# Another front for a two-layer decoder step: fp32 scores of folded queries in row and column groups of TensorE, and a gate by the exponential itself

## The chip, the cores and the metric

One Trainium2 chip. The program runs on all 8 cores, and each takes one of the 8 batch rows with no exchange. The metric is the device time of one execution in microseconds, that of the slowest core; lower is better.

## The reference, cut to what matters

Per core: `x` is 128 tokens by 128 features, the context `ctx` 120 by 128, everything fp32. Two layers follow one another, each with attention over the context and a feed-forward part; the change concerns the first layer and the seam to the second.

```python
def attn0(ctx, q):                        # 16 heads of 8
    v = einsum('lhd,ed->lhe', ctx.reshape(-1, 16, 8), Wv)
    k = einsum('lhd,ed->lhe', ctx.reshape(-1, 16, 8), Wk)
    q = einsum('qhd,ed->qhe', q.reshape(-1, 16, 8), Wq)
    attn = softmax(einsum('qhd,khd->hqk', q, k) / sqrt(128))
    return einsum('hqk,khd->qhd', attn, v).reshape(-1, 128) @ Wo.T + bo
def moe(x):
    shared = sum of 2 experts of 64: gelu(x @ up.T) @ down.T
    gate   = softmax(x @ router.T), all but the 4 largest of 16 set to 0
    return shared + sum over experts of (gelu(x @ up_r.T) * gate_r) @ down_r.T
x = x + attn0(ctx, layernorm(x))
x = x + moe(layernorm(x))
x = x + attn1(layernorm(x), ctx, mask)    # one head of 128
x = x + fast_feedforward(layernorm(x))    # trees of 15 nodes, 16 leaves, three nets, an attention over them
```

## The kernel before, in words

Everything fits one tile of 128 partitions, so there are no loops over data; each engine has its program written out by hand in one block, and semaphores tie the engines together. An engine works its list in order. All loads are issued by SP in the order `pa` (the folded projections' weights and the transposed context), `half` (an fp16 identity and the tree), `pb` (fp32 identity, value and output weights, context), `pc` (second layer's weights, router, biases), `down0`, masks, `up0`, `leafb`, `w1`, `w2`; only `x` is issued by ScalarE (lines 215 to 225, 311).

The first attention (lines 242 to 479, 617 to 714). Weights are folded on TensorE (L621) and applied to the context (L624). The normalized `x` and the keys are each split in an fp16 part and its rest (L454, L456, L315, L460), laid side by side so that 32 rows hold a head's products of parts, and transposed by TensorE through the fp16 identity (L631, L637), evacuated (L462, L464, L320). `scores(p)` (L658) and `scoresT(p)` (L665) make four heads each in the row group p of 32 rows; VectorE reduces the negative maximum (L435), `less_max` adds it to the transposed scores by a product with the identity (L672), ScalarE takes the exponential (L335). The probabilities are again split in fp16 halves (L418, L422, L273), and `values` (L687, L688) multiplies both with the three bf16 parts of the context's values and a column of ones. VectorE sums the parts and divides (L429, L430, L478), TensorE transposes (L714), and `Y0` (L721) applies the folded output weights, centred on GpSimd.

The mixture. `xc[1]` (L492) is the centred stream, beside its mean in column 128. Its mean square (L407), GpSimd's power to -1/2 (L235), the spread of rstd over columns by a transpose (L745) and `normalize` (L414) follow; the logits (L732) go to VectorE for the largest, the shift, ScalarE's exponential, the sum and the division (L496 to L514). ScalarE then calls Gelu once on one element (L360), which brings its table load. ScalarE and VectorE centre the down weights by rows, so that the sum stays centred (`down_sums` L326, `center_down` L484, L486). `moe_up` (L740), Gelu (L366), the gate's multiply (L526) and `moe_down` (L762) end it.

The second attention's constants (aK, cB, vo, ccol) are worked out beside the mixture; the second stream, its norm, scores and output are lines 536 to 560 and 773 to 795; the last feed-forward part is lines 797 to 861 and stays as it is. `warm` (L614) is a product of zeros of 512 columns, which nothing reads.

## Time and profile before

| | us |
|---|---|
| median of the runs shown (2) | 50.86 |
| their lowest and highest | 49.79, 51.93 |
| the profiled execution's own time | 50.0 |
| its span, slowest core (of 47.0 to 48.2) | 48.2 |
| TensorE busy | 39.4 (82%) |
| VectorE busy | 28.9 (60%) |
| ScalarE busy | 22.0 (46%) |
| GpSimd busy | 17.7 (37%) |

The span runs from a core's first to its last instruction; the time of an execution also holds what lies around it. Busy shares are means over stages with different limits, so the rows below are those of a chain, of stretches and of single instructions. An fp32 matmul shows as two rows, each over the same columns, so x8 are four products. In a tile's form, 32*120 128 columns means 32 rows, 120 stationary columns and 128 moving ones.

### The profile page before, as it was taken

What the parts mean: (1) busy time and instruction counts of PE and PEld (TensorE: products, weight loads), DVE (VectorE), ACT (ScalarE), POOL (GpSimd) and SP (SyncE); (2) the same over time, 40 slices, a digit from 0 to 9 for tenths busy, and PEclk for the clock granted to TensorE, in tenths of its full rate; (3) what the DMA queues carried; (4) which work ended last, traced back from release to release, by engine and by line L of the source; (5) the groups of instructions that cost most, each with busy time, mean ns of one, the idle gap of its engine ahead of it and who ended that gap; (6) DMA issues with size and microseconds to landing.
All of it is one profiled execution on the core that took longest, in us unless ns stands there. A gap on an engine that the chain in (4) does not pass through costs nothing.

```text
span 48.2 us, 873 instructions; the slowest of 8 cores (47.0 to 48.2 us)
## 1 busy us (share of the span) xinstructions
PE 39.4 (82%) x297; PEld 29.8 (62%) x297; DVE 28.9 (60%) x80; ACT 22.0 (46%) x76; POOL 17.7 (37%) x41
## 2 busy tenths in 40 slices
PE   2997307679999992989979997999999999999500
PEld 1313107468879461847959653549989999998200
DVE  0006540559889966847999729191889979543020
ACT  0902301733447991279999920300054499503400
POOL 3000406896084960049990040008004549700000
PEclk9999995555555569999999999999999999999999
DMA  0396939926999999998100000000000000000001
GB/s 0 31 338 157 60 135 280 347 64 203 367 334 367 326 306 306 319 296 367 82 0 7 0 0 7 0 0 0 0 14 0 0 0 0 0 0 0 0 0 54
DMA packets 1867, 5.74 MB, mean 119 GB/s; under 512 B 455, under 2 KB 1095, under 8 KB 1607
## 3 DMA queue, kind: packets, MB, share of 16 engines
q1 hardware_dynamic: 1719, 5.63, 38.8%
q10 hardware_dynamic: 144, 0.07, 0.5%
q8 instruction: 2, 0.03, 0.2%
q14 instruction: 2, 0.02, 0.1%
HBM read 5.63 MB, written 0.07 MB: 118 GB/s over the span
## 4 chain that ended last, share of the span: by engine, by line
PE 64%; DMA 12%; DVE 11%; issue 4%; ACT 2%; SPq 2%; DVEq 0%
DMA pb<-in_packb 12%; PE bank L800 12%; PE bank L827 11%; PE bank L614 8%; PE bank L762 5%; PE bank L672 5%; PE bank L665 2%; PE bank L653 2%; DVE downc L486 2%; PE bank L626 2%; PE bank L658 2%; DVE negmax L435 1%; PE bank L791 1%; PE bank L784 1%; PE bank L861 1%
## 5 line engine op out<-in xcount | busy, mean ns | idle before, releaser
L614 PE MATMUL bank<-zero 128*128 128x512 f16 x24 | 9.8, 489 | 0.9 <-DVE zero L439 0.9
L307 POOL TENSOR_TENSOR hid<-biased,taken 128x512 f32<-128x512 f32 x3 | 3.9, 1293 | 4.3 <-ACT biased L387 4.3
L235 POOL TENSOR_TENSOR rstd<-ve,minushalf 128x1 f32<-128x1 f32 x3 | 1.7, 561 | 10.1 <-DVE ve L407 6.0
L387 ACT ACTIVATE biased<-bank,pc 128x128 f32<-128x128 f32 x8 | 2.3, 368 | 6.1 <-PE bank L800 6.1
L800 PE MATMUL bank<-x3nT,w_sb 128*128 128x128 f32 x32 | 4.2, 280 | 0.0
L614 PEld LDWEIGHTS bank<-zero 128*128 128x128 f16 x24 | 2.7, 120 | 2.2 <-issue 1.1
L800 PEld LDWEIGHTS bank<-x3nT,w_sb 128*128 128x128 f32 x32 | 3.8, 192 | 0.1
L827 PE MATMUL bank<-hid,w_sb 128*128 128x128 f32 x32 | 3.8, 277 | 0.0
L335 ACT ACTIVATE probT<-bank 120x512 f32<-120x512 f32 x4 | 2.4, 597 | 3.1 <-PE bank L672 3.1
L827 PEld LDWEIGHTS bank<-hid,w_sb 128*128 128x128 f32 x32 | 3.7, 192 | 0.0
L273 POOL TENSOR_TENSOR probl<-probT,probh 120x512 f16<-120x512 f32 (+1 forms) x2 | 2.2, 1100 | 2.4 <-DVE probh L418 2.4
L435 DVE TENSOR_REDUCE negmax<-bank 128x4 bf16<-128x480 f32 x4 | 2.4, 653 | 0.9 <-PE bank L658 0.9
L672 PE MATMUL bank<-half_sb,negmax 128*120 128x128 f16 x16 | 2.7, 323 | 0.3 <-DVE negmax L435 0.3
L672 PEld LDWEIGHTS bank<-half_sb,negmax 128*120 128x120 bf16 x16 | 2.1, 215 | 0.9 <-DVE negmax L435 0.5
L326 ACT ACTIVATE downc<-down_sb 128x128 f32<-128x128 f32 x9 | 2.7, 318 | 0.0
L626 PE MATMUL bank<-pb 128*128 128x128 f32 x2 | 0.8, 500 | 2.2 <-DMA pb<-in_packb 2.2
L387 ACT ACTIVATE biased<-scaled,pc 128x128 f32<-128x128 f32 x8 | 2.4, 408 | 0.0
L827 PE MATMUL bank<-w_sb,hid 128*128 128x128 f32 x16 | 2.3, 276 | 0.0
L418 DVE CAST probh<-probT 120x512 f16<-120x512 f32 x3 | 2.0, 666 | 0.4 <-ACT probT L335 0.4
L589 DVE SCALAR_TENSOR_TENSOR hid<-biased,taken 128x512 f32<-128x512 f32 x2 | 2.2, 1091 | 0.1
L800 PE MATMUL bank<-x3cT,w_sb 128*128 128x128 f32 x16 | 2.2, 281 | 0.0
L422 DVE TENSOR_TENSOR probl<-probT,probh 120x512 f16<-120x512 f32 (+1 forms) x3 | 2.2, 780 | 0.0
(206 smaller groups left out, 95.7 us busy)
## 6 DMA issues: line engine op xcount, KB each, us to landing
w_sb<-in_w SPq DMA_DIRECT2D x2, 1536.0 KB, 15.8
down_sb<-in_down SPq DMA_DIRECT2D x1, 576.0 KB, 8.2
up_sb<-in_up SPq DMA_DIRECT2D x1, 576.0 KB, 11.1
pc<-in_packc SPq DMA_DIRECT2D x1, 429.0 KB, 7.2
pb<-in_packb SPq DMA_DIRECT2D x1, 257.0 KB, 5.8
leafb_sb<-in_leafb SPq DMA_DIRECT2D x1, 192.0 KB, 10.1
pa<-in_packa SPq DMA_DIRECT2D x1, 188.0 KB, 3.0
half_sb<-in_half SPq DMA_DIRECT2D x1, 128.0 KB, 3.6
```

The costliest lines, as they stand in the source:

```text
L273: pool.tensor_tensor(probl[:, p, cols], probT[:, p, cols], probh[:, p, cols], ALU.subtract).then_inc(s_plp, 1)
L307: pool.tensor_tensor(hid[:, 4 * g:4 * g + 4, :], biased[:, 4 * g:4 * g + 4, :], taken_of(g), ALU.mult).then_inc(s_hp, 1)
L326: act.activation(downc[:, c, 0:D], down0_sb[:, c, :], ACT.Copy, accum_out=dsum[:, c:c + 1]).then_inc(s_dsum, 1)
L335: act.activation(probT[:, p, :], SCT[p][0:S2, :], ACT.Exp, scale=SCALE).then_inc(s_p, 1)
L387: last = act.activation(biased[:, k, :], src, ACT.Relu, bias=pc[:, C_B1 + k:C_B1 + k + 1])
L422: dve.tensor_tensor(probl[:, p, cols], probT[:, p, cols], probh[:, p, cols], ALU.subtract).then_inc(s_plv, 1)
L435: dve.tensor_reduce(negmax[:, p, :], SC[p][:, 0:GROUPS * S2].rearrange("t (j k) -> t j k", k=S2), AX.X, ALU.max, negate=True).then_inc(s_n ...
L614: pe.matmul(where[:, :], zero[:, :].broadcast_to([128, 128]), zero[:, :].broadcast_to([128, 512]), start=True, stop=True)
L672: last = pe.matmul(SCT[p][0:S2, j * T:(j + 1) * T], negmax[:, p, j:j + 1].broadcast_to([T, S2]), identh, start=False, stop=True, skip_grou ...
L762: return pe.matmul(Y1[:, 0:DM], src[:, c, :], downc[:, c, :], start=first, stop=last)
L800: last = pe.matmul(fup(g)[:, i * T:(i + 1) * T], w1_sb[:, c * 128:(c + 1) * 128], src[:, :], start=True, stop=True)
L827: return pe.matmul(FACC[net][:, 0:128], *((w, act) if net < 2 else (act, w)), start=start, stop=stop)
```

## The change

Weights of queries and keys are folded on the chip from one head's 8x8 weights: 8 rows of `heads` give a 128x128 product, which VectorE masks with `blocks` to its diagonal 8x8 blocks (`bd`). `x` comes transposed as well (`px`) and is centred by a product with `cen` (the identity less 1/128, made on GpSimd with `affine_select`, as are the identity and the masks). `bd` applied to it gives the folded queries `xq`, 32 rows for four heads. The context, transposed (`pk`), is multiplied by four masks (`ctxpad`), so that one fp32 product per row group j gives four heads' scores over 480 columns. These use the queries before the division by the standard deviation; the transposed scores use the normalized ones (`xqn`), and the negative maxima are multiplied by the diagonal of rstd (`diag`) in `less_max`. Probabilities stay fp32. Values and denominators are products with 32 stationary columns (`vpad`, `onepad`), each in its own column group of 32, the transposed output accumulating in one bank over the four j.

The first stream, centred, accumulates in PSUM (`X1`) from the bias product, `x` and the attention, and transposed in `XT1`; its sum of squares is a Square with accumulation on ScalarE over 129 columns (the first holds the root of 128 eps). The gate is the exponential itself where a logit is among the largest; the reciprocal of the sum multiplies the mixture's result when `x2` is formed. The Gelu call stands behind the exponential, before the copies of RB1, `ccol` and `voT`. The down weights are no longer centred; x2 gets statistics of its own (bn_stats, bn_aggr), is transposed as it is, scored through centred query weights (`aqc`), and centred and transposed by a product with `cen` (XC2). The shared expert adds into X1.

In the loads `pa` goes; `heads` and `pk` are first on SP, `px` and then `x` on ScalarE; SP waits for `px` before it issues `pb`; `pb` loses the identity (198 KB left), `pc` the bias rows (about 302 KB left), `half` its identity, and moves behind `leafb`.

The diff, cut to its core:

```diff
...
-            sp.dma_start(pa[:, :], packa).then_inc(s_pa, 16)
-            sp.dma_start(half_sb[:, :], half).then_inc(s_half, 16)
+            sp.dma_start(heads[:, :], headw).then_inc(s_wh, 16)
+            sp.dma_start(pk[:, :], packk).then_inc(s_pk, 16)
+            sp.wait_ge(s_px, 16)
             sp.dma_start(pb[:, :], packb).then_inc(s_pb, 16)
...
+            sp.dma_start(half_sb[:, :], half).then_inc(s_half, 16)
...
+            pool.memset(cen[:, 0:D], -1.0 / D).then_inc(s_cm0, 1)
+            pool.wait_ge(s_cm0, 1)
+            pool.affine_select(cen[:, 0:D], cen[:, 0:D], [[-1, D]], ALU.not_equal, 1.0 - 1.0 / D, base=0, channel_multiplier=1
+                               ).then_inc(s_cen, 1)
+            pool.memset(cen[:, D:DM], 1.0 / D).then_inc(s_cen, 1)
+            pool.memset(blocks[:, :, :], 1.0).then_inc(s_bm0, 1)
+            pool.wait_ge(s_bm0, 1)
+            pool.affine_select(blocks[:, :, :], blocks[:, :, :], [[-HD, HEADS], [0, HD]], ALU.is_ge, 0.0, base=0, channel_multiplier=1
+                               ).then_inc(s_bm0, 1)
+            pool.wait_ge(s_bm0, 2)
+            pool.affine_select(blocks[:, :, :], blocks[:, :, :], [[HD, HEADS], [0, HD]], ALU.is_ge, 0.0, base=HD - 1,
+                               channel_multiplier=-1).then_inc(s_bm, 1)
...
+            pool.memset(ident[:, :], 0.0).then_inc(s_id0, 1)
+            pool.wait_ge(s_id0, 1)
+            pool.affine_select(ident[:, :], ident[:, :], [[-1, 128]], ALU.not_equal, 1.0, base=0, channel_multiplier=1).then_inc(s_id, 1)
...
+            pool.tensor_scalar(xb[:, :], px[:, X_T:X_T + T], px[:, X_BO:X_BO + 1], None, ALU.add).then_inc(s_xb, 1)
+            pool.memset(vpad[:, :], 0.0).then_inc(s_vp, 1)
+            pool.memset(onepad[:, :], 0.0).then_inc(s_op, 1)
...
+            pool.tensor_copy(slots(vpad), pb[0:S2, B_CTX:B_CTX + D].rearrange("s (j p e) -> s j p e", p=PER, e=HD)).then_inc(s_vp, 1)
...
+            act.dma_start(px[:, :], packx).then_inc(s_px, 16)
             act.dma_start(x_sb[:, :], x).then_inc(s_x, 16)
...
+            act.wait_ge(s_xc0p, 1)
+            act.activation(xcT0[:, :], XC0[:, 0:T], ACT.Copy).then_inc(s_xc0, 1)
+            act.wait_ge(s_xqp, 1)
+            act.activation(xq[:, :], XQ[:, 0:T], ACT.Copy).then_inc(s_xq, 1)
+            act.wait_ge(s_r0, 1)
+            act.wait_ge(s_id, 1)
+            act.activation(diag[:, :], ident[:, :], ACT.Copy, scale=rstd[:, 0:1]).then_inc(s_diag, 1)
+            for j in range(GROUPS):
+                act.wait_ge(s_sT, j + 1)
+                act.activation(probT[:, j, :], SCT[j][0:S2, :], ACT.Exp, scale=SCALE).then_inc(s_p, 1)
...
+            act.wait_ge(s_maskT, 16)
+            act.activation(mscaleT[:, :], maskT_sb[:, :], ACT.Copy, scale=SCALE).then_inc(s_mT, 1)
+            act.activation(mnegT[:, :], maskT_sb[:, :], ACT.Copy, scale=-NEG, bias=NEG).then_inc(s_mT, 1)
+            act.wait_ge(s_y0, 1)
+            act.activation(square[:, :], X1[:, 0:DM], ACT.Square, scale=float(D) ** -0.5, accum_out=ve[:, 1:2]).then_inc(s_ve, 1)
+            act.activation(aqc[:, :], CTXP[:, 256:256 + D], ACT.Copy).then_inc(s_cpr, 1)
+            act.wait_ge(s_cp, 7)
+            act.activation(aK[:, :], CTXP[:, P_K:P_K + S2], ACT.Copy).then_inc(s_cpr, 1)
+            act.activation(cB[:, :], CTXP[:, P_B:P_B + S2], ACT.Copy).then_inc(s_cpr, 1)
             act.wait_ge(s_lsh, 1)
             act.activation(lexp[:, :], lshift[:, :], ACT.Exp).then_inc(s_lexp, 1)
...
+            act.wait_ge(s_tiny, 1)
             act.activation(tiny[:, 1:2], tiny[:, 0:1], ACT.Gelu)
...
+            act.wait_ge(s_xn, 1)
+            act.activation(rb1[:, :], RB1[:, 0:T], ACT.Copy).then_inc(s_rb1, 1)
+            act.wait_ge(s_mT, 2)
+            act.activation(ccol[:, :], CTXP[0:S2, P_C:P_C + 1], ACT.Identity, scale=mscaleT[:, :], bias=mnegT[:, :]
+                           ).then_inc(s_ccol, 1)
+            act.activation(voT[:, :], CTXP[:, P_V:P_V + S2], ACT.Identity, bias=pc[:, C_BO:C_BO + 1]).then_inc(s_cpr, 1)
...
+            dve.wait_ge(s_pk, 16)
+            dve.tensor_tensor(ctxpad[:, :, :], pk[:, None, CX_T:CX_T + S2].broadcast_to([D, PER, S2]),
+                              pk[:, CX_G:CX_G + PER, None].broadcast_to([D, PER, S2]), ALU.mult).then_inc(s_pad, 1)
+            dve.wait_ge(s_fold, 1)
+            dve.wait_ge(s_bm, 1)
+            dve.tensor_tensor(bd[:, :], FOLD[:, 0:D], blocks[:, :, :].rearrange("p h e -> p (h e)"), ALU.mult).then_inc(s_bd, 1)
...
+            dve.wait_ge(s_xq, 1)
+            dve.wait_ge(s_rb0, 1)
+            dve.tensor_tensor(xqn[:, :], xq[:, :], RB0[:, 0:T], ALU.mult).then_inc(s_xqn, 1)
+            for j in range(GROUPS):
+                dve.wait_ge(s_sc, j + 1)
+                dve.tensor_reduce(negmax[:, j, :], SC[j][:, 0:PER * S2].rearrange("t (p k) -> t p k", k=S2), AX.X, ALU.max,
+                                  negate=True).then_inc(s_nm, 1)
+            dve.wait_ge(s_cvop, 1)
+            dve.tensor_copy(cvoT[:, :], CVO_P[:, 0:D]).then_inc(s_cvoT, 1)
+            dve.wait_ge(s_cvop, 2)
+            dve.tensor_copy(cvoc[:, :], CVO_P[:, 128:128 + DM]).then_inc(s_cvoc, 1)
+            dve.wait_ge(s_den, 1)
+            dve.reciprocal(rden[:, :], DEN[:, 0:T]).then_inc(s_rd, 1)
+            dve.wait_ge(s_pv, 1)
+            dve.wait_ge(s_rd, 1)
+            dve.tensor_tensor(onT[:, :], O[:, 0:T], rden[:, :], ALU.mult).then_inc(s_onT, 1)
+            dve.wait_ge(s_x1T, 1)
+            dve.tensor_copy(xcT[1][:, :], XT1[:, 0:T]).then_inc(s_xcT, 1)
...
+            dve.scalar_tensor_tensor(gate[:, :, :], rest[:, :, None].broadcast_to([T, EXPERTS, SHARE]), GONE / 2,
+                                     lexp[:, :, None].broadcast_to([T, EXPERTS, SHARE]), ALU.is_lt, ALU.mult).then_inc(s_gate, 1)
...
+            dve.scalar_tensor_tensor(x2[:, :], Y1[:, 0:D], lrec[:, :], x1s[:, 0:D], ALU.mult, ALU.add).then_inc(s_xc, 1)
+            dve.wait_ge(s_xc, 1)
+            dve.bn_stats(stats2[:, :], x2[:, :]).then_inc(s_ln2, 1)
+            dve.wait_ge(s_ln2, 1)
+            dve.bn_aggr(mv2[:, :], stats2[:, :]).then_inc(s_ln2, 1)
+            dve.wait_ge(s_ln2, 2)
+            dve.tensor_scalar(ve[:, 2:3], mv2[:, 1:2], EPS, None, ALU.add).then_inc(s_ve, 1)
...
+            def scores():
+                for j in range(GROUPS):
+                    pe.matmul(SC[j][:, 0:PER * S2], xq[32 * j:32 * j + 32, :], ctxpad[32 * j:32 * j + 32, :, :].rearrange("d p k -> d (p k)"),
+                              start=True, stop=True, tile_position=(32 * j, 0)).then_inc(s_sc, 1)
+            def scoresT():
+                for p in range(PER):
+                    for j in range(GROUPS):
+                        pe.matmul(SCT[j][0:S2, p * T:(p + 1) * T], ctxpad[32 * j:32 * j + 32, p, :], xqn[32 * j:32 * j + 32, :],
+                                  start=(p == 0), stop=False, tile_position=(32 * j, 0), skip_group_check=True)
+            def less_max(j):
+                pe.wait_ge(s_nm, j + 1)
+                for p in range(PER):
+                    last = pe.matmul(SCT[j][0:S2, p * T:(p + 1) * T], negmax[:, j, p:p + 1].broadcast_to([T, S2]), diag[:, :],
+                                     start=False, stop=True, skip_group_check=True)
+                last.then_inc(s_sT, 1)
+            def sums(j, dst, pad):
+                for p in range(PER):
+                    at = 128 * j + 32 * p
+                    last = pe.matmul(dst[32 * p:32 * p + 32, 0:T], pad[:, at:at + 32], probT[:, j, p * T:(p + 1) * T],
+                                     start=(j == 0), stop=(j == GROUPS - 1), tile_position=(0, 32 * p), skip_group_check=True)
+                return last
+            def denominators(j):
...
+            pe.wait_ge(s_wh, 16)
+            pe.matmul(FOLD[:, 0:D], heads[:, 0:D], heads[:, None, D:D + HD].broadcast_to([HD, HEADS, HD]), start=True, stop=True
+                      ).then_inc(s_fold, 1)
+            warm(2, cols=128)
+            pe.wait_ge(s_px, 16)
+            pe.wait_ge(s_cen, 2)
+            pe.matmul(XC0[:, 0:T], cen[:, 0:D], px[:, X_T:X_T + T], start=True, stop=True).then_inc(s_xc0p, 1)
+            warm(3, cols=128)
+            pe.wait_ge(s_bd, 1)
+            pe.wait_ge(s_xc0, 1)
+            pe.matmul(XQ[:, 0:T], bd[:, :], xcT0[:, :], start=True, stop=True).then_inc(s_xqp, 1)
+            warm(4, cols=128)
+            pe.wait_ge(s_r0, 1)
+            pe.wait_ge(s_id, 1)
+            spread(RB0, 0).then_inc(s_rb0, 1)
+            pe.wait_ge(s_xq, 1)
+            pe.wait_ge(s_pad, 1)
+            scores()
+            pe.wait_ge(s_xqn, 1)
+            scoresT()
+            pe.wait_ge(s_diag, 1)
+            less_max(0)
+            warm(4, DEN, 128)
+            less_max(1)
+            warm(2, DEN, 128)
+            pe.wait_ge(s_op, 2)
+            denominators(0)
+            pe.wait_ge(s_vp, 2)
+            values(0)
...
+            less_max(2)
...
+            pe.matmul(CVO_P[:, 0:D], pb[:, B_WO:B_WO + 128], pb[:, B_WV:B_WV + 128], start=True, stop=True).then_inc(s_cvop, 1)
+            denominators(1)
             less_max(3)
...
+            warm(2, cols=128)
             values(1)
...
+            pe.wait_ge(s_pc, 16)
+            for i, w in ((0, C_AK), (1, C_AV)):
+                pe.matmul(CTXP[:, i * 128:i * 128 + S2], pc[:, w:w + 128], pk[:, CX_T:CX_T + S2], start=True, stop=True
+                          ).then_inc(s_cp, 1)
+            pe.matmul(CTXP[:, 256:256 + D], pc[:, C_AQ:C_AQ + 128], cen[:, 0:D], start=True, stop=True).then_inc(s_cp, 1)
+            denominators(2)
...
+            pe.matmul(CVO_P[:, 128:128 + DM], cvoT[:, :], cen[:, :], start=True, stop=True).then_inc(s_cvop, 1)
             values(2)
+            denominators(3)
             values(3)
...
+            warm(2, WARM0)
+            pe.wait_ge(s_xb, 1)
+            pe.wait_ge(s_tiny, 3)
+            pe.matmul(X1[:, 0:1], epsrow[:, 0:T], epsrow[:, T:T + 1], start=True, stop=True, skip_group_check=True)
+            pe.matmul(X1[:, 1:DM + 1], xb[:, :], cen[:, :], start=False, stop=False, skip_group_check=True)
+            pe.matmul(XT1[:, 0:T], cen[:, 0:D], xb[:, :], start=True, stop=False, skip_group_check=True)
+            warm(4, WARM0, 128)
             pe.wait_ge(s_onT, 1)
...
+            pe.wait_ge(s_cvoc, 1)
+            pe.matmul(X1[:, 1:DM + 1], onT[:, :], cvoc[:, :], start=False, stop=True, skip_group_check=True).then_inc(s_y0, 1)
+            pe.matmul(XT1[:, 0:T], cvoc[:, 0:D], onT[:, :], start=False, stop=True, skip_group_check=True).then_inc(s_x1T, 1)
+            pe.wait_ge(s_cpr, 3)
+            pe.matmul(CTXP[:, P_K:P_K + S2], aqc[:, :], kT1[:, :], start=True, stop=True).then_inc(s_cp, 1)
+            pe.matmul(CTXP[:, P_B:P_B + S2], pc[:, C_BQ:C_BQ + 1].broadcast_to([128, 128]), kT1[:, :], start=True, stop=True
...
+            pe.matmul(CTXP[0:S2, P_C:P_C + 1], kT1[:, :], pc[:, C_BQ:C_BQ + 1], start=True, stop=True).then_inc(s_cp, 1)
+            pe.matmul(CTXP[:, P_V:P_V + S2], pc[:, C_AO:C_AO + 128], vT1[:, :], start=True, stop=True).then_inc(s_cp, 1)
...
+            pe.wait_ge(s_r, 1)
+            spread(RB1, 1).then_inc(s_rb, 1)
+            warm(2, WARM1, 128)
...
+                    pe.wait_ge(s_cpr, 6)
+                    pe.matmul(CTXP[0:S2, P_M:P_M + DM], voT[:, :], cen[:, :], start=True, stop=True).then_inc(s_vomp, 1)
...
+            pe.matmul(S1[:, 0:S2], x2T[:, :], aKm[:, :], start=True, stop=True).then_inc(s_as, 1)
+            pe.matmul(XC2[:, 0:T], cen[:, 0:D], x2T[:, :], start=True, stop=True).then_inc(s_xc2p, 1)
             pe.wait_ge(s_r, 2)
...
```

## Rows read from the trace of the kernel before

**Rows 1.** Spans and granted clock of two of the cores

```profile
core 5: 48.2 us, clock 0.894
core 7: 47.0 us, clock 1.000
```

**Rows 2.** Chain that ended last, core 5: start us, us, what

```profile
1.63 5.81 DMA pb<-in_packb
...
9.56 0.57 PE bank L658 x8
...
14.86 0.95 PE bank L653 x4
...
19.96 0.42 PE bank L721 x2
...
25.00 2.37 PE bank L762 x18
...
38.85 4.30 PE bank L827 x38
```

**Rows 3.** Chain that ended last, core 7

```profile
0.72 3.54 DMA x_sb<-in_x
```

**Rows 4.** Stretches of core 5: length, busy us and count of PE, PEld, DVE, ACT, POOL, PEclk, DMA share, GB/s

```profile
9.56:14.86 5.30, 5.03 (x50) 4.14 (x51) 4.12 (x7) 2.28 (x7) 3.11 (x6) 0.50 0.78 255
14.86:18.31 3.45, 3.42 (x40) 2.17 (x40) 2.77 (x6) 3.32 (x16) 2.42 (x5) 0.59 0.99 324
```

**Rows 5.** Loads of core 5: KB each, median us from issue to landing

```profile
up_sb<-in_up SPq DMA_DIRECT2D x1, 576.0 KB, 11.1
pc<-in_packc SPq DMA_DIRECT2D x1, 429.0 KB, 7.2
...
out<-out_sb SPq DMA_DIRECT2D x1, 64.0 KB, 1.6
...
maskT_sb<-in_maskT SPq DMA_DIRECT2D x1, 0.1 KB, 9.1
```

**Rows 6.** Timeline of core 5, statistics and GpSimd: start us, us, engine, line, what

```profile
3.98 0.29 DVE L441 BATCH_NORM_STATS2 stats<-x_sb 128x6 f32<-128x128 f32 x1 [3.12 <-DMA x_sb<-in_x]
...
4.52 0.15 DVE L445 TENSOR_SCALAR ve<-mv 128x1 f32<-128x1 f32 x1
...
4.83 0.55 POOL L243 TENSOR_TENSOR rstd<-ve,minushalf 128x1 f32<-128x1 f32 x1 [3.86 <-DVE ve L445]
...
24.60 0.73 POOL L297 TENSOR_SCALAR minusid<-pb 128x128 bf16<-128x128 f32 x1
```

**Rows 7.** Timeline of core 5, TensorE, row groups

```profile
9.92 0.36 PE L665 MATMUL bank<-xst,kst 32*120 32x128 f16 x2
9.96 0.28 PE L658 MATMUL bank<-kst,xst 32*128 32x120 f16 x1
...
10.29 0.31 PE L665 MATMUL bank<-xst,kst 32*120 32x128 f16 x1
```

**Rows 8.** Timeline of core 5, full-height products and 32-row ones in turn

```profile
12.10 0.68 PE L672 MATMUL bank<-half_sb,negmax 128*120 128x128 f16 x4
...
12.71 0.68 PE L665 MATMUL bank<-xst,kst 32*120 32x128 f16 x4
...
13.32 0.68 PE L672 MATMUL bank<-half_sb,negmax 128*120 128x128 f16 x4
```

**Rows 9.** Timeline of core 5, maxima

```profile
10.16 1.79 DVE L435 TENSOR_REDUCE negmax<-bank 128x4 bf16<-128x480 f32 x3 [0.74 <-PE bank L658]
```

**Rows 10.** Timeline of core 5, mixture and second norm

```profile
22.94 1.28 ACT L360 ACT_TABLE_LOAD   x1
...
27.74 0.29 DVE L407 CUSTOM_DVE_ANT_0 square<-x2c 128x128 f32<-128x128 f32 x1
...
27.95 0.08 DVE L407 DVE_READ_ACCUMULATOR2_ANT ve<- 128x1 f32 x1
```

475 lines of the change are left out of this document (138 added, 337 removed).

## The prediction

> **What bounds the kernel now.** First the spans of the cores: 47.0 to 48.2 us, so the slowest core stands for all [rows 1]. The profiled execution took 50.0 us for its 48.2 us of span; the 1.8 us around it are taken as unchanged. Second the chain that ended last on that core [rows 2]: until 7.43 us the end waits for the transfer of `pb`, which holds the identity and the weights of the transposes behind it; then scores, maxima and value products run to 18.3 us, the first attention's output lands at 20.38, the mixture's last product at 27.37, and products of the last stage fill nearly all that follows. Core 7 had `pb` early and waited for `x` and its normalization instead, and was 1.2 us ahead at the end [rows 1, 3]. So the front is one serial chain of load, split into halves, transpose, evacuate, score, maximum, subtract, exponential, split again, value product. Third the stretches [rows 4]: TensorE was granted half clock (its 1.2 GHz level) in 9.56 to 14.86 us although it was busy 5.03 of 5.30 us, and got 2.4 GHz only late in the next stretch.
>
> **The change, part by part.** Times are of the new kernel's span.
>
> *Start.* Gone are the fp16 halves of queries and keys, eight transposes and their copies, and the wait for `pb`. In their place: `heads` (4 KB), `px`, `pk` and `x` (63 to 66 KB each). The 64 KB store landed 1.6 us after issue and 64 KB of `x` among larger loads 3.5 us after it [rows 3, 5]: both are ends for the new loads; I take 2.5 us for `px` (3.2) and the same for `pk` and `x`, issued second (3.5 to 3.7). VectorE multiplies out `ctxpad` (480 columns, 0.6 us as for a 480-column maximum [rows 9]), masks the folded weights (0.3), and only then takes the statistics, which need 0.69 us from first to last [rows 6]: 3.6 + 0.6 + 0.3 + 0.7 = 5.2. GpSimd's power takes 0.55 [rows 6]: 5.8. The spread of rstd0 stands ahead of the scores in TensorE's queue, 0.3: scores start at 6.1, not at 9.56. The four `affine_select` of GpSimd are in no row. Lower bound 0.2 us each (less than any full-tile row), upper bound 1.0 us (above the 0.73 of a 128x128 cast on GpSimd [rows 6]); I take 0.6, near that row: `blocks` is ready at 3.4 and the last constant at 4.7, both just ahead of need; at 1.0 us each all shifts by about 1 us.
>
> *Scores.* An fp32 matmul is two instructions. One of 120 columns takes 0.95/4 = 0.24 us at 1.2 GHz (L653) and 4.30/38 = 0.113 us at 2.4 GHz (L827) [rows 2]. The four score products have 480 columns: 2 x 4 x 0.24 = 1.9 us at the low level if the four row groups run side by side, 7.6 us if not. The transposed scores are four per row group: again 1.9 us, or 7.6. The row groups do run side by side [rows 7]: scores of row group 2 (L658) start at 9.96 while the products ahead of them in program order (L665, row groups 0 and 1) still start until 10.29, each group at its own pace of 0.1 us. I take full overlap. The scores end at 8.0 and their transposes at 9.9; the four maxima (0.6 each [rows 9]) end at 10.5, behind other TensorE work.
>
> *From 9.9 us TensorE is the bound.* It issues in order: 16 subtractions of the maximum at 0.153 us, four in 0.61 [rows 8] = 2.45; eight 128-column warm products, 0.4; denominators and values, 32 fp32 matmuls with 32-column weights, four column groups at a time: 8 x 2 x 0.113 = 1.8; two products for the output weights and three for the second attention, 5 x 0.23 = 1.15. Sum 5.8, at 2.4 GHz: 15.7. ScalarE's exponentials (0.6 each) run beside. Then before the output: two 512-column warm products, 0.4, the bias products 0.55, four short warm ones, 0.2, beside VectorE's reciprocal and multiply (0.6): 16.9. Y0 lands 0.45 later, at 17.35, against 20.38: 3.0 us gained. The probabilities' halves, five VectorE and two GpSimd passes, go; what is late next is TensorE itself. The price of a column group is in no row: overlapped as the row groups are it is 1.8 us in all, one after another 7.3; I take 1.8, the row groups [rows 7] being the nearest.
>
> *Clock.* The step from 1.2 to 2.4 GHz came at the end of the old front after f16 products with short gaps and then dense fp32 ones [rows 4]. The new front is dense fp32 from 6.1 on. I take 2.4 GHz from about 10 us.
>
> *Loads in the new queue.* SP now waits for `px` before `pb`, so `pb` and `pc` are issued some 2 us later: `pc` then lands near 4.1 + 7.2 = 11.3 [rows 5] and is needed at about 13.5; the 0.1 KB mask column, now waited for by ScalarE ahead of the sum of squares, near 5.5 + 9.1 = 14.6, needed at 17.3; `up0` at some 17.5, from its 11.1, needed at 19. All are hidden, by 1.5 to 3 us; if SP stalls that much longer they are not. `half`, moved behind `leafb`, is needed past 30 us.
>
> *The mixture.* From Y0's landing, old: down products at +4.6 until +7.0 [rows 2]. New: TensorE waits for `aqc`, queued on ScalarE behind the square: +0.7. Two context products ahead of the logits: +1.15; logits, top, shift, exponential: +2.3. Then the Gelu table, 1.28 us [rows 10] and its tiny call: +3.85; copies of RB1, ccol and voT ahead of the first Gelu: +4.4; the last up group waits for voT's product and its own turn, +5.3; 18 down instructions at 0.113: +7.4, landing +7.5. The centring of the down weights (nine ScalarE sums, the VectorE pass that released L762) goes, but the table load stays in the chain and three things moved in front of it or behind it: +0.5 us. Mixture ends at 17.35 + 7.5 = 24.85.
>
> *Second norm.* Without centred weights x2 needs statistics, their aggregate and eps: 0.69 us [rows 6] against 0.29 for the sum of squares with its read [rows 10]. rstd2 comes 0.4 later; 0.1 of it lies beside the score product that the same VectorE instruction waits for: +0.3. The additional transposed centring is 0.23 us on TensorE within that wait.
>
> *Sum.* -3.0 + 0.5 + 0.3 = -2.2 us: 50.0 - 2.2 = 47.8 us. The two runs shown were 49.79 and 51.93, their median 50.86; the profiled 50.0 lies by the lower of them, and the forecast is a time to stand beside 50.0. About 2% is what a measurement of this kernel can tell from no change.
>
> **A rule that speaks against it.** At 12.71 and 13.32 us full-height products and 32-row products take turns, and each four still take 0.61 us from start to start, as their own pace says: no drain is seen [rows 8]. The Trainium skill (TensorEngine Tiling (Array Packing), Tiling Modes) states that a change of tiling mode drains TensorE; the trace does not agree for these.
>
> **Rivals.**
> 1. The clock stays at 1.2 GHz until the values are done, as it did before. Place: TensorE's queue from 9.9 us. It costs the warm, sum and fp32 terms again: 0.4 + 1.8 + 1.15 = 3.4 us, so 51.2, slower than before. From the point at which 2.2 us of this is paid, the gain is gone. For: half clock through a stretch 95% busy [rows 4]. Against: that stretch was f16 paced by weight loads, and the rise followed fp32 and warm products. Chance 0.14.
> 2. Column groups only half overlap: each fp32 matmul's second instruction holds the next tile's first, so 32 matmuls cost 0.113 each instead of a quarter of 0.226: 3.6 instead of 1.8, +1.8: 49.6, no change to be told. For: no row shows column groups, nor tiled fp32. Against: [rows 7]. Chance 0.12. The Trainium skill (TensorE: Matmul & The Clock Gate, Part 3) says that matmuls start and end strictly in program order; the trace does not agree for row groups [rows 7]. With no overlap at all, +5.5: 53.3, chance 0.04.
> 3. The start is later: `affine_select` at 1 us, or the small loads at 3.5 us: +1.0, 48.8. Chance 0.07.
> 4. Every switch between column groups and full width drains: ten switches at 0.1 us (four products are busy 0.68 us for their 0.61 of pace [rows 8], rounded up): also +1.0, 48.8; 0.03. This is the drain rule of the Trainium skill's tiling page at work.
>
> **Numbers.** The forecast itself has 0.60, with a range of its own from 46.6 (2.4 GHz already during the scores, 0.9 us less, and the subtractions below 0.153 us each) to 49.0. Range for 8 in 10: 46.4 to 51.0; it leaves out rival 1 at its full price and the full loss of overlap, 0.18. Faster by over 2% (under 49.0): 0.60 + 0.06 of rivals 3 and 4 = 0.66. Within 2%: their rest and rival 2, 0.16. Slower: rival 1 and no overlap, 0.18.
>
> **What would show it.** Right: first score product near 6.1, the scores' starts within 0.2 us of each other, four column-group products sharing one pace, 2.4 GHz by 11 us, Y0 landing near 17.4, mixture's last product near 24.9, rstd2 some 1.7 us behind it. Wrong: score ends stepped by a full product each; a clock row of 0.5 past 14 us; TensorE idle before L626's successor on `pb` or before the context products on `pc`; Y0 past 19.5. If Y0 is early but the end is not, the mixture's new queue on ScalarE was sized too small.

## The result, and the profile after

The changed kernel took 51.2 us (median of 11 runs), the kernel before 49.94 (10 runs): a ratio of 1.022 with an interval of 1.015 to 1.028. It is slower, by about 2%; 47.8 had been forecast. In some executions of either kernel the cores of a die run slower: the ratios, their intervals and the median spans below are of the other executions, and the rows are of a second profile of the changed kernel, since its first was such an execution (51.03 us, ratio of that batch 1.021, interval 1.013 to 1.028).

The spans of its cores, to be read beside [rows 1]:

```profile
core 3: 47.5 us, clock 0.992
core 4: 45.8 us, clock 0.997
...
core 6: 49.0 us, clock 1.000
```

Before, the cores lay between 47.0 and 48.2; now one is at 45.8 and another at 49.0, and the slowest sets the time. Where the time lies, by the timelines' start times (mean of the eight cores; in brackets the spread from first to last core where it matters):

| stage | before | changed | forecast of the difference |
|---|---|---|---|
| start to first score product | 9.25 | 7.02 (6.4 to 7.6) | -3.5 |
| first score to Y0's product | 10.05 | 10.68 (9.6 to 11.7) | +0.5 |
| Y0's product itself starts at | 18.7 to 19.9 | 16.0 to 19.2 | -3.0 |
| Y0 to the transpose of the second stream | 7.87 | 8.68 | +0.5 |
| from there to the transposed scores | 1.81 | 2.15 | +0.3 |
| from there to the instruction that writes the output | 16.31 | 16.65 | 0 |
| time outside the slowest core's span (median) | 1.8 | 2.0 | 0 |

The chain that ended last, first on core 4, then on core 6 (start us, us, what), answers to [rows 2]:

```profile
6.47 1.02 PE bank L560 x8
7.49 0.87 PE bank L567 x32
```

```profile
1.22 3.67 DMA pk<-in_packk
...
6.53 0.57 POOL rstd L255
...
7.62 1.91 PE bank L560 x8
9.54 1.71 PE bank L567 x32
11.24 0.61 PE bank L574 x4
```

L560 are the scores: eight instructions of 480 columns in four row groups. On core 4 they take 1.02 us, on core 6 1.91; the transposed scores (L567) 0.87 against 1.71, four subtractions (L574) 0.38 against 0.61. Core 6 does this work at the 1.2 GHz level, core 4 at 2.4. The trace's records put the rise to 2.4 GHz at 4.5 us on core 4, 4.6 on core 7, 9.2 to 10.1 on four cores, 11.7 on core 2 and 12.6 on core 6; from score to Y0 these take 9.6, 10.6 to 11.0, 11.6 and 11.7 us in the same order. Core 6 also waited until 4.9 us for `pk`. Before, this stage ran at 1.2 GHz until 15.7 to 17.7 us on every core, and all lay within 1.2 us at Y0; now they lie within 3.2.

The chain of core 3, an ordinary core, shows the rest:

```profile
0.98 2.74 PE bank L550 x6
3.73 0.72 PE bank L602 x2
...
7.17 1.91 PE bank L560 x8
9.09 0.98 PE bank L567 x32
```

Six zero products (L550) hold the first real one (L602) until 3.73 us. Its operand `heads` was there long before: with three zero products, in warm3 below, the same product starts at 2.45. `px`, for the product behind it, lands 1.9 us after issue, at 2.7. And core 3's TensorE timeline, from the scores through the stretch where column groups and full width take turns to Y0:

```profile
7.10 1.98 PE L560 MATMUL bank<-ctxpad,xq 32*128 32x480 f32 x8
...
9.99 0.43 PE L574 MATMUL bank<-diag,negmax 128*120 128x128 bf16 x4
10.26 0.39 PE L550 MATMUL bank<-zero 128*128 128x128 f16 x4
...
11.21 0.43 PE L582 MATMUL bank<-probT,onepad 120*32 120x128 f32 x8 [0.21 <-ACT probT L314]
11.42 0.43 PE L582 MATMUL bank<-probT,vpad 120*32 120x128 f32 x8
11.78 0.43 PE L574 MATMUL bank<-diag,negmax 128*120 128x128 bf16 x4
12.05 0.44 PE L632 MATMUL bank<-pb 128*128 128x128 f32 x2
12.42 0.43 PE L582 MATMUL bank<-probT,onepad 120*32 120x128 f32 x8
12.78 0.43 PE L574 MATMUL bank<-diag,negmax 128*120 128x128 bf16 x4
...
14.15 0.39 PE L641 MATMUL bank<-cen,pc 128*128 128x128 f32 x2
14.47 0.43 PE L582 MATMUL bank<-probT,onepad 120*32 120x128 f32 x8
...
16.05 0.61 PE L550 MATMUL bank<-zero 128*128 128x512 f16 x2
...
17.67 0.44 PE L657 MATMUL bank<-cvoc,onT 128*128 128x129 f32 x2
```

Read the differences of the starts. Eight column-group instructions with eight more behind them: 11.21 to 11.42, 0.21 us. Eight with a full-width product behind them: 11.42 to 11.78, and 12.42 to 12.78, 0.36 us. The value products lie in five stretches (16, 8, 8, 8 and 24 instructions), so there are five such changes, on every core. The changes the other way cost too: L641's two instructions take 0.32 us with column groups behind them (14.15 to 14.47); what they take without, 0.23, is in cols_together below.

The kernel before shows the same, though the prediction read [rows 8] otherwise. The row behind them, core 5's timeline:

```profile
13.80 0.63 PE L614 MATMUL bank<-zero 128*128 128x512 f16 x1
```

Four full-height products with 32-row ones behind them take 0.61 us (12.10 to 12.71); with another full-height product behind them 0.48 (13.32 to 13.80). So the 0.61 was not the products' own pace: it held a change of tiling, of 0.13 us.

Behind Y0, the part of core 3's timeline around ScalarE's queue:

```profile
18.15 0.28 ACT L324 ACTIVATE square<-bank 128x129 f32<-128x129 f32 x1 [2.77 <-PE bank L657]
...
18.41 0.27 ACT L326 ACTIVATE aqc<-bank 128x128 f32<-128x128 f32 x1
...
18.74 0.48 PE L661 MATMUL bank<-kT,aqc 128*128 128x120 f32 x2 [0.40 <-ACT aqc L326]
...
20.69 1.28 ACT L333 ACT_TABLE_LOAD   x1
...
22.49 0.34 ACT L339 ACTIVATE voT<-bank,pc 128x120 f32<-128x120 f32 x1
22.73 0.36 ACT L346 ACTIVATE gelu<-bank 128x256 f32<-128x256 f32 x1
```

TensorE stands 0.40 us for `aqc`, which needs nothing of Y0 and only sits behind the square. The table load ends at 21.97, and three copies, `voT`'s the last, come ahead of the first Gelu at 22.73.

### The profile page after: what moved, and what is told of

It is laid out like the page before. It is cut to its first block, busy times and chain, and to the rows that moved or that the text cites. A ratio compares the mean times of both kernels' runs of the same rounds, so it can differ in the third digit from the quotient of the medians.

```text
span 50.6 us, 981 instructions; the slowest of 8 cores (45.5 to 50.6 us)
## 1 busy us (share of the span) xinstructions
PE 42.9 (85%) x362; PEld 32.3 (64%) x362; DVE 22.9 (45%) x64; ACT 18.6 (37%) x56; POOL 14.5 (29%) x40
## 4 chain that ended last, share of the span: by engine, by line
PE 58%; ACT 9%; DVE 8%; DMA 8%; issue 5%; POOL 3%; SPq 1%; DVEq 0%; POOLq 0%
PE bank L766 11%; PE bank L738 9%; DMA pk<-in_packk 8%; PE bank L582 5%; PE bank L560 4%; PE bank L704 4%; PE bank L567 3%; PE bank L550 3%; ACT L333 3%; PE bank L574 2%; POOL rstd L231 2%; PE bank L555 2%; PE bank L639 1%; ACT probT L314 1%; POOL rstd L255 1%
## 5 line engine op out<-in xcount | busy, mean ns | idle before, releaser
L550 PE MATMUL bank<-zero 128*128 128x128 f16 (+1 forms) x40 | 9.3, 346 | 1.0 <-DVE zero L394 1.0
L550 PEld LDWEIGHTS bank<-zero 128*128 128x128 f16 x40 | 3.9, 116 | 2.8 <-issue 1.5
L396 DVE TENSOR_TENSOR ctxpad<-pk 128x480 f32<-128x480 f32 x1 | 0.7, 659 | 4.4 <-DMA pk<-in_packk 4.4
L567 PEld LDWEIGHTS bank<-xqn,ctxpad 32*120 32x120 f32 x32 | 2.0, 319 | 0.9 <-issue 0.5
L676 PE MATMUL bank<-x1nT,up_sb 128*128 128x128 f32 x14 | 2.0, 282 | 0.3 <-DVE x1nT L392 0.3
L738 PEld LDWEIGHTS bank<-x3cT,w_sb 128*128 128x128 f32 x16 | 2.0, 194 | 0.2 <-issue 0.2
L676 PEld LDWEIGHTS bank<-x1nT,up_sb 128*128 128x128 f32 x14 | 1.7, 191 | 0.5 <-DVE x1nT L392 0.5
L766 PEld LDWEIGHTS bank<-w_sb,hid 128*128 128x128 f32 x16 | 2.0, 191 | 0.0
L560 PE MATMUL bank<-ctxpad,xq 32*128 32x480 f32 x8 | 2.0, 1083 | 0.0
```

The source lines that it names most:

```text
L550: pe.matmul(where[:, 0:cols], zero[:, :].broadcast_to([128, 128]), zero[:, :].broadcast_to([128, cols]), start=True, stop=True, skip_group ...
L560: pe.matmul(SC[j][:, 0:PER * S2], xq[32 * j:32 * j + 32, :], ctxpad[32 * j:32 * j + 32, :, :].rearrange("d p k -> d (p k)"), start=True, s ...
L567: pe.matmul(SCT[j][0:S2, p * T:(p + 1) * T], ctxpad[32 * j:32 * j + 32, p, :], xqn[32 * j:32 * j + 32, :], start=(p == 0), stop=False, til ...
L676: last = pe.matmul(UP[i][:, (c - c0) * T:(c - c0 + 1) * T], up0_sb[:, c * 128:(c + 1) * 128], src[:, :], start=True, stop=True)
L738: last = pe.matmul(fup(g)[:, i * T:(i + 1) * T], w1_sb[:, c * 128:(c + 1) * 128], src[:, :], start=True, stop=True)
L766: return pe.matmul(FACC[net][:, 0:128], *((w, act) if net < 2 else (act, w)), start=start, stop=stop)
```

## The experiments

Two theories were set against each other. One: the changed kernel loses by four parts of its own (changes of tiling in the value products, the queue on ScalarE behind Y0, a wait on VectorE in the third stream, and late loads with the zero products ahead). The other: only the luck of the clock on the slowest core costs it, and none of the parts gives anything when undone. Each ratio is to the kernel before, on the same chip. "Slowest span" is the median over runs of the slowest core's span: 47.90 for the kernel before, 48.85 for the changed one.

**The changed kernel again.**

> The changed kernel once more, as the mark for the others of this chip. Theory A (the front follows the clock and the landing of the small loads on the slowest core): the spans of the eight cores lie 2 us or more apart, against 1.2 us before, and cores that get 2.4 GHz near 4 us and keep it are 1.5 to 2 us ahead of those that get it near 9.5 us. Rival B (a fixed loss on every core, behind the front): all cores lie within 1.2 us and none is ahead of the old kernel's. Time near 51.0 us, 1.0 over the kernel before by both.

50.88 us, ratio 1.021 (1.013 to 1.028): the result stands, and its profile is the one above. The spans lie 3.2 us apart, and at Y0 the two cores whose clock rose by 4.6 us are 1.6 to 2.2 us ahead of the four with 9.2 to 10.1, as theory A of the expectation had it. But the stages behind Y0 are longer by a fixed amount on every core, so both kinds of loss are there.

**`aqc` ahead of the square** on ScalarE, and ahead of the wait for the mask column:

```diff
+            act.activation(aqc[:, :], CTXP[:, 256:256 + D], ACT.Copy).then_inc(s_cpr, 1)
             act.wait_ge(s_maskT, 16)
...
-            act.activation(aqc[:, :], CTXP[:, 256:256 + D], ACT.Copy).then_inc(s_cpr, 1)
             act.wait_ge(s_cp, 7)
```

> One copy of ScalarE (aqc) ahead of the wait for the first attention's output, nothing else. If the logits wait for that copy, as the chain of waits shows, they start 0.7 us sooner after Y0 and the whole is 0.6 to 0.9 us faster than the changed kernel, 50.2 to 50.5. If the Gelu table load and the copies behind it would be as late anyway, it moves by less than 0.2.

50.03 us, ratio 0.998 (0.993 to 1.004): level with the kernel before. Y0 to the transpose of the second stream fell from 8.68 to 8.22 us on every core. So 0.46 of the 0.85 us is this stage's. The rest lies outside what was edited and is not explained; what differs from run to run is when each core's clock rises and its loads land.

**The centring of the second stream on VectorE** in place of GpSimd, ahead of its wait for the sum:

```diff
-            pool.tensor_scalar(xc[2][:, 0:D], x2[:, :], mv2[:, 0:1], None, ALU.subtract).then_inc(s_x2c, 1)
-            pool.tensor_tensor(xc[2][:, D:DM], mv2[:, 0:1], x1s[:, D:DM], ALU.add).then_inc(s_x2c, 1)
...
+            dve.tensor_scalar(xc[2][:, 0:D], x2[:, :], mv2[:, 0:1], None, ALU.subtract).then_inc(s_x2c, 1)
+            dve.tensor_tensor(xc[2][:, D:DM], mv2[:, 0:1], x1s[:, D:DM], ALU.add).then_inc(s_x2c, 1)
             dve.wait_ge(s_asb, 1)
```

> The centring of the second stream on VectorE, in the time in which it waits for the exponential's sum, instead of on GpSimd behind rstd2. If GpSimd's two passes release the third stream's sum (a gap of 0.47 us on VectorE), the gap goes and the kernel is 0.3 to 0.4 us faster than the changed one, 50.7. If the products of the second attention are as late, nothing moves.

50.83 us, ratio 1.020 (1.013 to 1.027): nothing. VectorE's timeline of core 3, the changed kernel first, then this one:

```profile
30.57 0.29 DVE L489 TENSOR_TENSOR x3cT<-bank,streamT 128x128 f32<-128x128 f32 x1
31.07 0.22 DVE L492 TENSOR_SCALAR sumsq<-bank 128x1 f32<-128x1 f32 x1 [0.22 <-issue]
```

```profile
31.57 0.29 DVE L489 TENSOR_TENSOR x3cT<-bank,streamT 128x128 f32<-128x128 f32 x1 [0.43 <-DVE streamT L486]
31.77 0.21 DVE L492 TENSOR_SCALAR sumsq<-bank 128x1 f32<-128x1 f32 x1
```

The gap in front of `sumsq` is gone (0.20 from start to start, not 0.50), and one of 0.43 us stands in front of `x3cT`. GpSimd's lateness was not the cause, as its own row on core 3 of the changed kernel says too: it was done at 28.44, 2.6 us before `sumsq`. Why the gap moved is not settled.

```profile
28.25 0.19 POOL L290 TENSOR_TENSOR x2c<-mv,x1s 128x1 f32<-128x1 f32 x1
```

**The column groups together**: all subtractions and the output-weight and context products first, then denominators and values of all four groups back to back.

```diff
             less_max(1)
-            warm(2, DEN, 128)
...
-            denominators(0)
...
-            values(0)
             less_max(2)
+            less_max(3)
...
-            denominators(1)
-            less_max(3)
-            warm(2, cols=128)
-            values(1)
...
-            denominators(2)
...
+            warm(4, DEN, 128)
...
+            denominators(0)
...
+            values(0)
+            denominators(1)
+            values(1)
+            denominators(2)
             values(2)
```

> The eight groups of column-group products one behind the other, the full-width products all ahead of them: two changes of tiling instead of eleven, the same work (two short warm products fewer). If each change from column groups to full width costs what the trace of the changed kernel shows (0.36 us for a group with a change behind it, 0.22 without), the values end 0.8 to 1.2 us sooner and the whole is about 50.1. If the 0.36 is the ordinary pace, the end of the values stays within 0.3 us, less what the exponentials now hide worse.

49.31 us, ratio 0.987 (0.982 to 0.992): 1.6 us less than the changed kernel, with as many short zero products as it has. Core 1's chain has the value products in one row, of 64 instructions; below it, rows of its TensorE timeline:

```profile
13.35 1.88 PE bank L582 x64
```

```profile
11.79 0.44 PE L628 MATMUL bank<-pb 128*128 128x128 f32 x2
...
12.50 0.39 PE L633 MATMUL bank<-cen,pc 128*128 128x128 f32 x2
12.73 0.39 PE L635 MATMUL bank<-cen,cvoT 128*128 128x129 f32 x2
12.96 0.39 PE L550 MATMUL bank<-zero 128*128 128x128 f16 x4
13.28 0.43 PE L582 MATMUL bank<-probT,onepad 120*32 120x128 f32 x8
...
15.17 0.61 PE L550 MATMUL bank<-zero 128*128 128x512 f16 x2
```

That is 0.235 us for eight, where eight with a change behind them had taken 0.36. From score to Y0 it took 9.6 to 9.7 us on cores whose clock rose at 8.8 to 10.3, against 10.6 to 11.0 for rises at 9.2 to 10.1: about 1.0 us gained. The changes of tiling account for it. The 64 instructions take 1.89 us from start to start (13.28 to 15.17); in their five stretches in the changed kernel's core 3 they took 2.44 (0.57, three times 0.36, 0.80). The five fp32 products of full width take 1.17 (11.79 to 12.96); between column groups they took 1.65. The first difference, 0.55, is the changes out of column groups, the second, 0.48, those into them with the slower first instruction behind a change. Two cores at 2.4 GHz throughout, core 4 of the changed kernel and core 0 of this one, show the same two differences. Of the waits for exponentials only the one ahead of the first stretch (0.4) had been there, and here the subtractions wait for the maxima instead. Its slowest core had its rise at 12.2 us and Y0 at 17.8, where the changed kernel's had 12.6 and 19.2. Of the 1.6 us, 1.0 is so accounted for; the rest, as with `aqc`, is not.

**Fewer and more zero products ahead of the front**, three or nine in place of six (`warm(6)` becomes `warm(3)` or `warm(9)`).

> Three instead of six products of zeros ahead of the first load. On the cores whose first real product waited for the sixth (it started at 3.73 us right behind it) the front may start up to 1.0 us sooner, at the landing of the loads. Theory A (the level of TensorE's clock in the front decides): no core gets 2.4 GHz near 4 us any more, so none has scores in 1.0 us, all take 1.9, and the rise comes at 9 to 13 us; the fast cores lose 1.5 us, the slow ones gain up to 0.8. Rival (the clock is of no weight, the start is): all cores gain about 0.8.

> Nine instead of six. The first real product moves from 3.73 to about 5.0 us at the low level. Theory A: more cores get 2.4 GHz by 4 to 6 us, and where they do, scores and transposed scores take 1.0 and 0.9 instead of 1.9 and 1.7, so that those cores lose only 0 to 0.5 us, and the slowest core is no later than before. Rival (the start alone counts): every core loses 1.3 us, the whole is 52.2.

Three: 50.80 us, ratio 1.016 (1.011 to 1.022). Nine: 51.21 us, ratio 1.017 (1.012 to 1.022). The slowest span is 48.70 for both, against 48.85 with six: no difference to be told. The chains show two effects that cancel, core 7 with three and core 3 with nine:

```profile
2.45 0.79 PE bank L602 x2
...
5.97 1.91 PE bank L560 x8
```

```profile
5.00 0.58 PE bank L602 x2
...
7.60 1.02 PE bank L560 x8
```

With three the first real product comes at 2.4, the scores come up to 1.2 us sooner where `pk` has landed early, and begin at 1.2 GHz on all cores, since none rose before 7.8 us. With nine the scores come at 7.1 to 8.4, but five of eight cores rose at 4.0 to 5.7 us and did them at 2.4 GHz, from score to Y0 in 9.6. In the ten profiles with the new front and six zero products, 18 of 80 cores rose by 4.7 us and kept 2.4 GHz, at most four of one profile's eight. Three and nine have one profile each, but both point one way: more early work on TensorE brings the rise forward on some of the cores, and costs the wait in its queue.

**The big loads behind the small ones**: SP waits for `pk` and `x` too before it issues `pb`.

```diff
             sp.wait_ge(s_px, 16)
+            sp.wait_ge(s_pk, 16)
+            sp.wait_ge(s_x, 16)
             sp.dma_start(pb[:, :], packb).then_inc(s_pb, 16)
```

> SP also waits for pk and x before it issues pb and all behind it. If pk and x land late on some cores (3.6 to 4.4 us after issue instead of 1.9 to 2.2) because pb and pc follow them into the queues, they land within 2.4 us on all cores, the latest start of the scores is near 7.2, and the whole is 0.2 to 0.5 us faster than the changed kernel. If the late landings come from elsewhere, the spread of the starts stays, and pb and all behind it are up to 2 us later for nothing.

50.06 us, ratio 1.007 (1.003 to 1.011). But `pk` still took 3.1 to 3.4 us on four cores and `x` 3.3 to 3.6 on six, so the loads behind them are not what makes them late, and the gain can't be put down to the edit's mechanism: the scores of the last core started at 7.32 against 7.55. Inconclusive.

**VectorE's second wait earlier**: the wait for the centred stream, which stood between `x3cT` and `sumsq`, is put ahead of the wait before `streamT`.

```diff
+            dve.wait_ge(s_x2c, 2)
             dve.wait_ge(s_asb, 1)
...
             dve.wait_ge(s_av, 1)
-            dve.wait_ge(s_x2c, 2)
```

> VectorE's wait for the centred second stream stands ahead of the product with the exponential's sum, where the engine waits anyway, and no longer between the third stream and its sum. If the second wait between the two instructions opens the gap of 0.3 us there, it goes and the kernel is 0.3 faster than the changed one, 50.6. If the gap belongs to the place in VectorE's program (with two more instructions ahead it stood one instruction sooner, 0.43 us), it stays where it is, and so does the time.

50.43 us, ratio 1.007 (1.002 to 1.011). VectorE's timeline of core 3:

```profile
31.12 0.29 DVE L490 TENSOR_TENSOR x3cT<-bank,streamT 128x128 f32<-128x128 f32 x1
31.33 0.21 DVE L492 TENSOR_SCALAR sumsq<-bank 128x1 f32<-128x1 f32 x1
```

From start to start 0.21 again instead of 0.50, and the last stage takes 16.47 us instead of 16.65. So the gap in this place went when the second of its two waits did. But two waits are not enough to make it: centre_on_dve keeps both in front of `sumsq` and has 0.20 there. What makes the gap stays open. By the stage alone the edit gives 0.18 us of the 0.45; the rest of the difference to the changed kernel is not explained.

**Column groups together and `aqc` early**, both edits in one kernel.

> The column groups together and the aqc copy early, both at once. If the two places are in series on every core, their gains add: values end 1.1 us sooner and the stretch from the output product to the second stream takes 8.2 instead of 8.7, 1.5 us in all, 49.3 at most and less than the kernel before. If the one hides the other, it stays at the 49.3 of the column groups alone or above.

48.93 us, ratio 0.976 (0.968 to 0.985). Score to Y0 is 8.8 to 9.7 and Y0 to the transpose 8.22, as in the two kernels alone: the gains add, and the kernel is faster than the one before.

**The mixture's queue in order of need**: `aqc` early; the copies for the second attention behind Gelus; RB1's copy on VectorE; voT's product behind the mixture's last one, with one zero product fewer behind it. In short, with long lines cut at `...`:

```diff
-            act.activation(rb1[:, :], RB1[:, 0:T], ACT.Copy).then_inc(s_rb1, 1)
...
-            act.activation(ccol[:, :], CTXP[0:S2, P_C:P_C + 1], ACT.Identity, ...
-            act.activation(voT[:, :], CTXP[:, P_V:P_V + S2], ACT.Identity, ...
             for i, (c0, c1) in enumerate(GELUS):
...
+            act.activation(ccol[:, :], CTXP[0:S2, P_C:P_C + 1], ACT.Identity, ...
+            act.activation(voT[:, :], CTXP[:, P_V:P_V + S2], ACT.Identity, ...
```

> The changed kernel with the mixture's queue on ScalarE put right alone: aqc early, RB1 copied by VectorE, and the copies for the second attention behind the Gelus, so that only the exponential and the table load stand ahead of the first Gelu. If the lengthening of the mixture (8.7 us from the output product to the second stream's transpose, 7.9 before) came from that queue, it falls to 6.5 to 7.2 us and the whole is 1.5 to 2.0 faster than the changed kernel, near 49.2. If the Gelu table or TensorE bound it anyway, it stays above 8.0.

49.60 us, ratio 0.982 (0.972 to 0.992). Y0 to the transpose took 7.57 us on every core, 1.1 less than in the changed kernel and 0.3 less than in the kernel before, but not as little as expected. The ratio rests on two runs, the stage's length on all eight cores. The timeline of core 0 shows what stands at the stage's end:

```profile
23.69 2.05 PE L701 MATMUL bank<-down_sb,gated 128*128 128x128 f32 x16
...
25.23 0.62 DVE L459 SCALAR_TENSOR_TENSOR lres<-lpart,pb,leafb_sb 128x384 f32<-128x384 bf16 x1
...
25.88 0.35 DVE L464 SCALAR_TENSOR_TENSOR x<-bank,lrec,x1s 128x128 f32<-128x128 f32 x1
```

The sixteen down products end at 25.74, and `x` (L464) starts 0.14 us later. In the changed kernel, on core 3, they end at 25.81 and `x` starts at 25.95, 0.14 later as well. So the down products bound the end of the stage in both; the leaves' instruction `lres`, which ends at 25.85, does not hold `x` by anything that shows.

**All four together** (column groups, the mixture's order, the early wait).

> Column groups together, aqc early, ScalarE's queue in the mixture put right, VectorE's wait for the second stream early. In series: 1.1 + 1.7 + 0.2 us off the changed kernel, 47.8 to 48.2, at least 3 per cent under the kernel before. If clock and landing on the slowest core eat it, it stays over 48.8.

48.39 us, ratio 0.970 (0.964 to 0.975): the best of the study, 3% under the kernel before. The slowest span is 46.40. The chain of its slowest core in the profile:

```profile
13.34 1.88 PE bank L581 x64
...
16.95 0.28 PE bank L655 x2
```

Y0's product starts at 16.79 in this core's timeline (the chain counts it from the end of what stands before it), and at 16.7 to 17.6 on the eight: about what the forecast had for the change (16.9), though the scores still start at 7.1 and not at 6.1.

**Two dead loads in the kernel before**: `x` once more on ScalarE's queue and once more at the end of SP's, to give it the changed kernel's number of loads; they feed nothing.

> The kernel before with two loads of x more into tiles that nothing reads, one behind x on ScalarE's queue, one last on SP's. The changed kernel's time lies 2.02 us over its slowest core's span, the old one's 1.82. If the second load on ScalarE's queue or the number of loads makes the 0.2, this one lies 2.0 over its span; if it lies at 1.8, the 0.2 has another cause.

50.53 us, ratio 1.010 (1.003 to 1.018). The time outside the slowest span is 1.85 us, as without them (1.81), while every kernel with the new front has 1.94 to 2.09. So neither the two loads more nor a second load on ScalarE's queue makes these 0.2 us; the 0.6 us lost lies in the span (48.60 against 48.05).

## Why the prediction was wrong

It forecast -2.2 us, and the profiled executions have 50.0 and 51.03: +1.0. The miss of 3.2 us by its own terms, on the slowest core: the scores start at 7.55 instead of 6.1 (+1.45), the stage from there to Y0's product takes 11.66 instead of 10.8 (+0.86), the mixture is 0.8 longer instead of 0.5 (+0.3), the third stream 0.33 instead of nothing, and 0.2 lies outside the span. So the step that failed most is the start, and the next the one clock time for all cores.

- *Start.* "Scores start at 6.1" was wrong by 0.3 on the fastest core, 1.0 on an ordinary one and 1.5 on the slowest. Of the ordinary core's path I had only followed the normalization on VectorE and GpSimd; the end of the wait came from TensorE's queue, where six zero products, 2.74 us at 1.2 GHz, stand ahead of the fold, and its four serial steps follow. With three of them, in warm3, the two cores whose loads had all landed early started their scores at 5.9 and 6.0. On the slowest core it was `pk` at 3.7 us and `x` at 3.9, the far end that I had taken from the rows and given 0.07 as rival 3, of one transfer instead of the latest of eight cores' transfers. `affine_select` took 0.29 to 0.41 us, less than the 0.6 taken.
- *Scores.* Right: four row groups run side by side in fp32 too, 1.9 us for the four products at the low level.
- *TensorE from 9.9 us.* From first score to Y0's product the forecast has 10.8 us, and the mean is 10.68, but by errors that cancel. On core 3, from start to start: it took 2.89 us instead of 3.8 to the first subtraction, since the clock rose at 9.2; the sixteen subtractions took 1.0 instead of 2.45. Against that stand a wait of 0.4 for the first exponential, taken as running beside; the 64 column-group instructions, 2.44 instead of 1.8; the five fp32 products between them, 1.65 instead of 1.15; the products ahead of Y0, 1.6 instead of 1.2. The overlap of the column groups is full, as taken (1.88 for 64 instructions in one row against 1.8), so rival 2 is false.
- *The drain.* Rival 4 had 1.0 us at a chance of 0.03, because [rows 8] seemed to show no drain. It was true, and at its price: the changes cost 0.55 + 0.48 = 1.0 us, as cols_together shows. The reading of [rows 8] was the error. Their 0.61 us for four products, taken as the products' own pace, holds a change (0.48 without one), and besides it was read at 1.2 GHz; the 0.153 that the sum took for a subtraction has both in it. The Trainium skill (TensorEngine Tiling (Array Packing), Tiling Modes) says that a change of tiling mode drains TensorE; for column groups the changed kernel's trace agrees, with 0.36 us against 0.21 for the same eight instructions. The trace of the kernel before, which the prediction took to disagree, agrees too, with 0.61 against 0.48 for four products.
- *Clock.* "I take 2.4 GHz from about 10 us" held on four cores (9.2 to 10.1). Two rose by 4.6 us, and two only at 11.7 and 12.6; in the old front nothing of this showed, since all cores went through it at 1.2 GHz. One time was taken for eight cores; the kernel's time is that of the slowest, and a spread of 1.2 us at Y0 became 3.2. Over all profiles with this stage the stage's length follows the rise: 9.57 us on each of the 18 cores that rose by 5.7 us and kept the level, 10.1 to 11.2 for a rise between 8.3 and 10.5 with scores at 7.1 or later and six zero products, 11.4 to 11.7 for one between 11.7 and 12.6. Rival 1, the low clock until the values are done, did not come about on any core. The rise was moved only on some of the cores (warm3, warm9), so the weight of this step is read from the spread and not isolated by an experiment.
- *Loads in the new queue.* None of the moved loads was waited for, as forecast; `pc` landed 3.9 to 5.0 us after issue, sooner than the 7.2 taken.
- *The mixture.* The mechanism was right, the size not: +0.81 instead of +0.5. `aqc` alone is 0.46 of it and the rest of the queue's order 0.65, as aqc_early and mix_order show; without them the stage is 0.3 us shorter than before, where the forecast had seen only a loss.
- *Second norm.* Right: +0.34 for +0.3.
- *The third stream* was taken as unchanged. From `x3cT` to `sumsq` it takes 0.50 us instead of 0.21. wait_early takes that gap away and gets back 0.18 us of the stage's 0.34; its cause is not shown.
- *Outside the span* 0.2 us came on top, in every kernel with the new front. Its cause is open; two loads more do not make it.

## What to carry over

Where all cores must finish, put the latest core's load and the latest core's clock into the sum, not a typical one: a front that gets shorter than the moment of the clock's rise turns that moment into a term of the path, different on each core. A pace is good for the shape, the data type and the clock level it was read at, and for what stands behind it: a pace read only where two kinds of product take turns already holds the price of the turn, so look for a place without one. A duration from a stretch at 1.2 GHz is not that of 2.4. When work is shortened, order each engine's queue anew by need: here reordering the queues of three engines turned a loss of 2% into a gain of 3%.

## What the runs showed of the hardware that was not expected

- Column groups (120x32, fp32) of one kind run four side by side, eight instructions in 0.21 to 0.235 us; a full-width product behind them starts 0.14 us later than the groups' own pace, and column groups behind two fp32 instructions 0.09 later (0.32 against 0.23). Five stretches of them in place of one cost 1.0 us.
- The level of the clock must be read off the products' pace before the first recorded change: the stretch of core 6 with its scores is printed with a granted clock of 1.00, though its 480-column products ran as slowly as 1.2 GHz gives. Columns as in [rows 4]:

```profile
7.62:11.24 3.62, 3.62 (x42) 2.47 (x42) 1.97 (x4) 0.00 (x0) 2.09 (x9) 1.00 0.62 194
```

- The same program met its rise at 4.5 us on one core and at 12.6 on another. In the ten profiles with six zero products ahead, nine of 80 cores rose at 3.6 to 4.3 us, lost the level again at 7.0 to 7.7 and regained it at 10.4 to 14.1; where the stage from score to Y0 was the changed kernel's, it took them 11.2 to 12.0 us, about as long as the latest risers. No such core is in the changed kernel's profile above.
- `px`, the first load of ScalarE's queue, took 1.9 to 2.0 us on each core; `x`, the second and no larger, 3.3 to 3.9 on seven of eight, and on six still with no large load issued before it had landed (loads_wait). Core 3's loads:

```profile
px<-in_packx ACTq DMA_DIRECT2D x1, 64.5 KB, 1.9
x_sb<-in_x ACTq DMA_DIRECT2D x1, 64.0 KB, 3.4
```

- A wait that had been fulfilled 2.6 us earlier stood where a gap of 0.3 us on VectorE opened (0.50 for 0.21 from start to start), and the gap went when the wait moved two instructions ahead; with the wait in place and two instructions more ahead of it, the gap stood elsewhere. The cause is not shown.
